# The last head of a product-key memory layer, worked in two halves of the tokens

## The diff under test

The gather of the last head is no longer done in 32 chunks of 770 columns but in 64 half chunks: first all 32 table chunks for tokens 384 to 768, then all 32 for tokens 0 to 383, each half with a PSUM bank of its own. The rings hold eight half chunks each in place of four whole ones; the eight spread buffers now hold half chunks. The attention of the head before runs in the first 32 half steps. The attention of the finished half of the last head runs at fixed steps of the second 32, and its layer-norm statistics too. The other half's attention stands between the taps of the first half's FIR. The last head's causal masks are added by matmuls of the identity with the mask, which start the scores' sum in PSUM; VectorE then takes maxima, and ScalarE exponentials, straight from PSUM. The halves come in the order 1, 0. In the experts, the last four second-layer units are scaled and rectified by VectorE in place of ScalarE, the first half's output product stands ahead of the last two units, and the table load ahead of the gate's exponential stands after two rectifications instead of before them.

```diff
+PARTS = ((384, FLAT), (0, 384))
+NHALF = 4 * CH
+LM_MASK_AT, LM_KEYS_AT, LM_VALUES_AT, LM_TURN_AT, LM_OUT_AT = 34, 36, 38, 46, 51
+LM_MAX_AT, LM_RES_AT, LM_STATS_AT = 39, 53, 56
+LM_VS_AT, LM_EXP_AT, LM_PTS_AT = 40, 42, 48
+KV_AT = 33
+TOT_K, TB_K, PT_K, PV_K = 1, 3, 4, 7
...
+            def spread_half(k):
+                c, (lo, hi) = k % (2 * CH), PARTS[k // (2 * CH)]
+                sp.wait_ge(s.dp_ready, BEFORE + k + 1)
...
+                sp.dma_start(sp_sb[:, k % NS, 0:hi - lo], src[:, lo:hi].unsqueeze(0).broadcast_to([NK, 2, hi - lo])
...
+            def add_half(k):
...
+                tt(dh_sb[:, k % (2 * ND), 0:n], sp_sb[:, k % NS, 0:n], s0r[:, LAST % 2, lo:lo + n], ALU.add).then_inc(s.dp_ready, 1)
...
+            for k in range(NHALF):
+                exps_half(k)
+                if k < 2 * CH:
+                    attend(LAST - 1, k)
...
-            for a in range(2):
-                values_out(H - 1, a, TAIL_VW[a])
-            prob_exps(H - 1, 0)
-            prob_exps(H - 1, 1)
-            probs_out(H - 1, 0, TAIL_BANK[0])
             preload_sqrt(5)
-            probs_out(H - 1, 1, TAIL_BANK[1])
             deviation_rq(0)
+            preload_exp(6)
             turned_in(0)
+            last_values_out(1)
+            last_exps(1)
+            preload_sqrt(7)
             residual_out(0)
...
-            preload_exp(6)
-            for u in range(3):
-                rectify(u, 1)
+            rectify(0, 1)
+            rectify(1, 1)
+            preload_exp(8)
+            rectify(2, 1)
...
-            for u in range(EP, 2 * EP):
-                rectify(u, 1)
...
+            for k in range(NHALF):
+                weigh_half(k)
+                if k == 0:
+                    normed_kv(LAST - 1)
+                if k < 2 * CH:
+                    attend(LAST - 1, k)
+                if k == KV_AT:
+                    last_kv(0)
+                if k == LM_MAX_AT:
+                    last_max(0)
+                if k == LM_RES_AT:
+                    last_sums(0)
+                    last_residual(0)
+                if k == LM_STATS_AT:
+                    stats_rq(0)
+
             norm_rq(0)
+            last_kv(1)
             shifted_in(0)
-            prob_sums(H - 1, 1)
-            to_residual(H - 1, 1, TAIL_BANK[1])
-            dve.wait_ge(s.res_att, 2 * H + 1)
+            last_max(1)
+            last_probs_out(1)
+            last_sums(1)
+            last_residual(1)
             stats_rq(1)
...
+            for u in range(EP):
+                gated(u)
+            scaled(4)
+            scaled(5)
+            gated(4)
+            gated(5)
+            finished(0)
+            for u in (6, 7):
+                scaled(u)
+                gated(u)
+            finished(1)
...
+            def gather_half(k):
...
+                last = mm(ps[:, 5 - i, 0:n], tab_sb[:, c // GRP, c % GRP], wh_sb[:, k % (2 * NW), 0:n], start=(c == 0), stop=(c == 2 * CH - 1))
+                last.then_inc(s.w_used, 1)
...
+            def last_mask(i):
...
+                mm(ps[:, q, 0:2 * TILE], ident, mask0.unsqueeze(1).broadcast_to([TILE, 2, TILE]), start=True, stop=False)
+                mm(ps[0:n1, q + 1, 0:2 * T], ident[0:n1, 0:n1], mask1.unsqueeze(1).broadcast_to([n1, 2, T]), start=True, stop=False)
...
-            for a in range(2):
-                key_scores(H - 1, a, TAIL_BANK[a])
-                values(H - 1, a, TAIL_VW[a])
-            keep_busy(1, 4)
-            for a in range(2):
-                turn_probs(H - 1, a, TAIL_BANK[a])
-                output(H - 1, a, TAIL_BANK[a])
-            keep_busy(2, 4)
+            queries(LAST - 1, 0)
+            for k in range(NHALF):
+                gather_half(k)
+                if k < 2 * CH:
+                    attend(LAST - 1, k)
+                if k == Z_AT:
+                    turn_z(LAST)
+                for at, step in ((LM_MASK_AT, last_mask), (LM_KEYS_AT, last_keys), (LM_VALUES_AT, last_values), (LM_TURN_AT, last_turn),
+                                 (LM_OUT_AT, last_output)):
+                    if k == at:
+                        step(0)
+            last_mask(1)
             normed_turned(0)
-            totals(0)
+            last_keys(1)
+            last_values(1)
             pe.wait_ge(s.fir_w, 1)
-            filtered(0, {TURN_K: lambda: totals_out(0)})
+            filtered(0, {TOT_K: lambda: totals(0), TB_K: lambda: totals_out(0), PT_K: lambda: last_turn(1), PV_K: lambda: last_output(1)})
             normed_turned(1)
             totals(1)
...
-            for u in range(EP, 2 * EP):
-                layer2(u)
+            layer2(4)
+            layer2(5)
             experts_out(0)
+            layer2(6)
+            layer2(7)
             experts_out(1)
```

More of the change, by code:

```diff
@@ L371, in _ @@
             store_second(0)
-            for h in range(H):
+            def spread_half(k):
+                c, (lo, hi) = k % (2 * CH), PARTS[k // (2 * CH)]
+                sp.wait_ge(s.dp_ready, BEFORE + k + 1)
+                src = s1d.rearrange("a p n -> (a p) n")[LAST * NK + 2 * c:LAST * NK + 2 * c + 2]
+                sp.dma_start(sp_sb[:, k % NS, 0:hi - lo], src[:, lo:hi].unsqueeze(0).broadcast_to([NK, 2, hi - lo])
+                             ).then_inc(sp_in[k % NS], 16)
+            for h in range(LAST):
                 for c in range(2 * CH):
@@ L389, in _ @@
                         expert_weights(c // 6)
-            for a, (lo, hi) in enumerate(HALF_T):
-                sp.wait_ge(s.out_ready, a + 1)
+            for k in range(NHALF):
+                spread_half(k)
+                if k < 8 and k % 2 == 0:
+                    next_table(LAST, NTG // 2 + k // 2)
+                if k == Z_STORE_AT:
+                    store_z(LAST)
+                if k == Z_LOAD_AT:
+                    spread_z(LAST)
+            for i in range(2):
+                lo, hi = HALF_T[1 - i]
+                sp.wait_ge(s.out_ready, i + 1)
                 sp.dma_start(out[:, lo:hi], rest[:, lo:hi]).then_inc(s.out_done, 16)
@@ L504, in add @@
                 tt(d_sb[:, c % ND], sp_sb[:, c % NS], s0r[:, h % 2], ALU.add).then_inc(s.dp_ready, 1)
-            for h in range(H):
+            def add_half(k):
+                n = PARTS[k // (2 * CH)][1] - PARTS[k // (2 * CH)][0]
+                lo = PARTS[k // (2 * CH)][0]
+                pool.wait_ge(sp_in[k % NS], 16 * (LAST * (2 * CH // NS) + k // NS + 1))
+                if k < 2 * ND:
+                    pool.wait_ge(s.w_ready, 2 * ND + 2 * (BEFORE - ND + k // 2 + 1))
+                else:
+                    pool.wait_ge(s.w_ready, 2 * BEFORE + k + 1)
+                if k == 0:
+                    pool.wait_ge(s.s0_out, 2 * H)
+                tt(dh_sb[:, k % (2 * ND), 0:n], sp_sb[:, k % NS, 0:n], s0r[:, LAST % 2, lo:lo + n], ALU.add).then_inc(s.dp_ready, 1)
+            for h in range(LAST):
                 for c in range(2 * CH):
                     add(h, c)
+            for k in range(NHALF):
+                add_half(k)
             pool.wait_ge(s.s1_stored, 16 * (H // 2))
@@ new lines, in last_exps @@
+            def last_exps(i):
+                act.wait_ge(s.nm_ready, 2 * LAST + i + 1)
+                q = TAIL_BANK[i]
+                for b in range(2):
+                    at = 2 * (1 - i) + b
+                    nc.scalar.activation(a0[:, at], ps[:, q, b * TILE:(b + 1) * TILE], ACT.Exp, bias=amax[:, 0, at:at + 1],
+                                         accum_out=asum[:, 0, at:at + 1])
+                    last = nc.scalar.activation(a1[:, at], ps[0:T - TILE, q + 1, b * T:(b + 1) * T], ACT.Exp,
+                                                bias=amax[0:T - TILE, 1, at:at + 1], accum_out=asum[0:T - TILE, 1, at:at + 1])
+                last.then_inc(s.p_exp, 1)
@@ new lines, in _, with turned_in @@
+            for k in range(NHALF):
+                exps_half(k)
+                if k < 2 * CH:
+                    attend(LAST - 1, k)
+                if k == Z_OUT_AT:
+                    z_out(LAST)
+                for at, step in ((LM_VS_AT, last_values_out), (LM_EXP_AT, last_exps), (LM_PTS_AT, last_probs_out)):
+                    if k == at:
+                        step(0)
+            def turned_in(i):
+                a = 1 - i
+                act.wait_ge(s.lt_turned, 2 * i + 1)
+                if i == 0:
@@ L1119, in prepare, with weigh_half @@
                             first_best(h + 2, k)
-            for h in range(H):
+            def weigh_half(k):
+                n = PARTS[k // (2 * CH)][1] - PARTS[k // (2 * CH)][0]
+                if k < 2 * NW:
+                    dve.wait_ge(s.w_used, BEFORE + k // 2 + 1)
+                else:
+                    dve.wait_ge(s.w_used, NW + BEFORE + k - 2 * NW + 1)
+                dve.wait_ge(s.e_ready, 2 * BEFORE + k + 1)
+                nc.vector.scalar_tensor_tensor(wh_sb[:, k % (2 * NW), 0:n], dh_sb[:, k % (2 * ND), 0:n], 0.0, ps[:, k % 2, 0:n],
```

(101 more changed lines are left out.)

175 lines of the change are left out of this document (114 added, 61 removed).

## What the kernel has to compute

```python
# product-key memory: for each token and head, a softmax over the 16 best of 64 x 64 keys
k = jnp.einsum('bnhk,bnhkd->bnhd', kv_scores, keys_table[ind])
v = jnp.einsum('bnhk,bnhkd->bnhd', kv_scores, values_table[ind])
sim = jnp.where(causal, jnp.einsum('bihd,bjhd->bhij', q, k), neg)
out = jnp.einsum('bhij,bjhd->bhid', jax.nn.softmax(sim, axis=-1), v)
h = h + out.transpose(0, 2, 1, 3).reshape(b, n, HEADS * DIM) @ Wo
# FIR over the past tokens, of layernorm(h)
h_hatt = sum(memory_weights[l] * shifted(x, l) for l in 1..40) + memory_weights[0] * (total - win)
h = h + x @ W1 + h_hatt @ W2 + bias
# experts, of layernorm(h), gated by a softmax of the mean over the batch
h1 = relu(bn(x @ W1[e] + b1)); h2 = relu(bn(h1 @ W2[e] + b2))
h = h + sum over e of w[f, e] * (h2 @ Wo[e] + bo)
```

## The kernel as it stood

| | |
|---|---|
| time, median of 3 runs | 558.83 us (556.79 to 559.03) |
| the profiled execution | 558.46 us, span 556.7 us |
| TensorE busy | 533.9 us, 96% of the span |
| GpSimd busy | 446.2 us, 80% |
| VectorE busy | 426.0 us, 77% |
| ScalarE busy | 380.4 us, 68% |

### One profiled run, no edit

How to read it: one execution, slowest core, us unless ns; L and a number is a source line. 1 busy time by engine, 2 the same in 40 slices (tenths; PEclk the granted TensorE clock), 3 DMA queues, 4 the chain that set the end, 5 groups by cost and what they waited for, 6 DMA issues and landing times.

```text
span 556.7 us, 8494 instructions
## 1 busy us (share of the span) xinstructions
PE 533.9 (96%) x2110; PEld 314.4 (56%) x2110; DVE 426.0 (77%) x1544; ACT 380.4 (68%) x879; POOL 446.2 (80%) x349
## 2 busy tenths in 40 slices
PE   4999799999999999999999999999999999969997
PEld 3557455555565556555655565565556555656552
DVE  3357788979988998999799989988987867653213
ACT  3325476877887869687877787787778686751261
POOL 5830698999999999999999999999999999700000
PEclk9975799999999999999999999999999999978998
DMA  7001987888889989998889899888988987000000
GB/s 242 1 2 57 328 266 283 287 307 307 267 284 282 310 278 305 301 343 308 274 279 308 283 296 286 302 282 278 291 301 277 283 275 246 4 1 1 0 1 14
DMA packets 50017, 125.79 MB, mean 226 GB/s; under 512 B 5760, under 2 KB 6480, under 8 KB 49968
## 3 DMA queue, kind: packets, MB, share of 16 engines
q1 hardware_dynamic: 49680, 124.96, 69.0%
q10 hardware_dynamic: 288, 0.30, 0.2%
HBM read 123.43 MB, written 1.80 MB: 225 GB/s over the span
## 4 chain that ended last, share of the span: by engine, by line
PE 76%; DVE 14%; ACT 5%; issue 3%; POOL 1%; DMA 1%; SPq 0%; DVEq 0%; ACTq 0%; POOLq 0%
PE ps L1423 51%; DVE rings L1047 6%; PE ps L1541 3%; PE ps L1334 2%; ACT ps L701 2%; PE ps L1460 1%; PE ps L1457 1%; PE ps L1490 1%; PE ps L1264 1%; PE ps L1469 1%; PE ps L1576 1%; PE ps L1568 1%; PE ps L1439 1%; PE ps L1607 1%; PE ps L1371 1%
## 5 line engine op out<-in xcount | busy, mean ns | idle before, releaser
L504 POOL TENSOR_TENSOR rings<-sp_sb,s0t 128x770 f32<-128x770 f32 x256 | 420.5, 1695 | 20.4 <-ACT s0t L622 17.7
L1423 PE MATMUL ps<-rings,tab_sb 128*128 128x384 f32 (+1 forms) x1024 | 361.6, 498 | 4.7 <-issue 3.1
L701 ACT ACTIVATE ps<-rings,eps_sb 128x384 f32<-128x384 f32 (+1 forms) x512 | 278.6, 576 | 85.1 <-DVE rings L1047 75.0
L1047 DVE SCALAR_TENSOR_TENSOR rings<-rings,ps 128x384 f32<-128x384 f32 (+1 forms) x512 | 260.3, 549 | 53.2 <-ACT ps L701 45.9
L1423 PEld LDWEIGHTS ps<-rings,tab_sb 128*128 128x128 f32 x1024 | 183.2, 190 | 140.3 <-DVE rings L1047 37.8
L939 DVE MATCH_REPLACE8 zbc<-zbc,kv 128x64 f32<-128x64 f32 x96 | 19.1, 207 | 0.0
L1334 PE MATMUL ps<-m_sb,x 64*128 64x256 f32 x48 | 18.1, 526 | 0.1
L935 DVE MAX8 zbc<-kv 128x8 f32<-128x64 f32 x96 | 15.8, 211 | 2.7 <-ACT kv L592 2.6
L768 ACT ACTIVATE sp_sb<-ps,bn 128x386 f32<-128x386 f32 x16 | 10.4, 669 | 8.9 <-PE ps L1568 4.9
L943 DVE MAX8 zbc<-zbc 128x8 f32<-128x64 f32 x98 | 16.1, 212 | 0.0
L1541 PE MATMUL ps<-s0t 128*128 128x386 f32 x44 | 16.1, 501 | 0.0
(11 more groups left out here) (298 smaller groups left out, 543.5 us busy)
## 6 DMA issues: line engine op xcount, KB each, us to landing
sp_sb<-s1d SPq DMA_DIRECT2D x256, 385.0 KB, 4.5
tab_sb<-in_table SPq DMA_DIRECT2D x64, 256.0 KB, 4.9
zbc<-zd SPq DMA_DIRECT2D x8, 384.5 KB, 5.8
s1d<-s0t SPq DMA_DIRECT2D x4, 385.0 KB, 5.0
s0t<-in_moe_w SPq DMA_DIRECT2D x5, 256.0 KB, 5.3
zbc<-in_pkw SPq DMA_DIRECT2D x1, 256.0 KB, 4.5
wqo_sb<-in_wqo SPq DMA_DIRECT2D x1, 256.0 KB, 4.7
const_sb<-in_const ACTq DMA_DIRECT2D x1, 224.5 KB, 3.7
```

The lines of the kernel that those rows point to most:

```text
L504: tt(d_sb[:, c % ND], sp_sb[:, c % NS], s0r[:, h % 2], ALU.add).then_inc(s.dp_ready, 1)
L701: nc.scalar.activation(ps[:, a, 0:hi - lo], d_sb[:, c % ND, lo:hi], ACT.Exp, bias=eps_sb[:, 2:3]).then_inc(s.e_ready, 1)
L1047: nc.vector.scalar_tensor_tensor(w_sb[:, c % NW, lo:hi], d_sb[:, c % ND, lo:hi], 0.0, ps[:, a, 0:hi - lo], ALU.is_ge, ALU.mult).then_inc(s ...
L1423: last = mm(ps[:, 4 + a, 0:hi - lo], tab_sb[:, c // GRP, c % GRP], w_sb[:, c % NW, lo:hi], start=(c == 0), stop=(c == 2 * CH - 1))
```

## Expected

The prediction took TensorE as the bound where the change acts. From 558.8 us it took 9.2 (gather's end to second FIR) and 2.7 (experts), added 5 for the gather, and gave 552.0 us, range 546.5 to 557.5.

## Timing with the edit

Slower: a run takes 1.4% more time than it did.

The changed kernel took 565.25 us (median of 10, 562.33 to 570.7) beside 557.73 us for the one before (median of 10): the ratio is 1.0143, 95% interval 1.0115 to 1.0172. It is slower. The ratio is formed from runs in the faster of the two states that executions fall into, so it is not quite that of the two medians. The profiled execution took 565.65 us, its span is 563.8 us, 7.1 us more than before. From here on, the lengths of stretches are what is compared: the times of one kernel vary by several us (562.33 us at a mean granted clock of 0.970, 570.7 us at 0.955 for the changed one), while the last gather itself ran at a granted clock of 1.00 in the profiles shown. A granted clock of 1.00 is 2.4 GHz, one of 0.50 is 1.2 GHz.

A forecast was written before the change was run, and what follows sets the result against it.

The forecast's parts named there:

- half steps and handovers: Last gather in 64 half steps, previous head's attention within 32, handovers in half the time: 1.5 us allowed.
- What bounds the gather: Where the change acts, TensorE is the bound; its matmuls wait for VectorE 5.3 us in all, never above 0.6 at once.
- The own half's matmuls: In the last gather, one half's masks, keys, values, turn and output add about 3.5 us of TensorE.
- the strongest way to the other side: GpSimd pays a fixed cost twice, handovers stall every engine, gather grows over 12 us: 560 us; slower given 0.07.
- From the gather's end to the second FIR: Serial chain after the last gather: about 18 us instead of 27.3, so 9.2 us less.
- The expert part: Behind the second FIR: 1.28 us table load leaves the chain, four expert layers shrink from 4.49 to about 3: 2.7 less.
- The sum: Whole kernel: 558.8 - 9.2 - 2.7 + 5 = 552 us; faster by over 0.5% given 0.81.

## Review

### Why the prediction was wrong

**The main cause.** The changed kernel is 1.43% slower (1.15 to 1.72%) because the last head's gather grew by 13.4 us (51.6 to 65.0 us in the profiles), while the attention behind it shrank by 8.9 us. The forecast had 5 us for that growth, 3.5 us for the last head's own matmuls and 1.5 us for the half steps and handovers, and the second of these terms failed: it measured about 8.9 us. The other 4.1 us between the two profiles lie behind the second FIR, where the forecast had 2.7 us less and TensorE's granted clock was 0.50 for 13.7 us, where it had been so for 3.4 us.

**What bounds the gather.** The prediction said TensorE, since its waits for VectorE came to 5.3 us in the last head's stretch and never above 0.6 us at once. That was right for the kernel before: TensorE was busy for all 51.5 us. But it was read as a property of the gather, to which only TensorE's new work has to be added, and those waits were a sign of how little VectorE had in hand. In the trace of before, VectorE had finished a piece of weights 1.0 us on average before TensorE began on it (0.1 to 2.3 us over the 64 pieces, where a whole chunk of two pieces took TensorE 1.6 us), and for 16 of the 64 it was 0.4 us or less. In the changed kernel it was 0.4 us or less for 39 of 64, TensorE's weight loads waited 18.0 us for VectorE, up to 1.5 us at once, and TensorE was idle for 5.4 us.

**The own half's matmuls, forecast as 3.5 us.** TensorE's chain and timeline in the changed kernel give 1.08 us for the masks (0.43 and 0.65), 1.30 for the keys, 0.83 for the values, 0.46 for the turn (the transposition of the probabilities) and 0.86 for the output: 4.5 us. The term was a little under-sized. The gather's own matmuls cost 4.1 us more too (44.8 us busy before, 48.95 after); the rest of the growth is idle time, 5.4 us where there was none (the two busy times overlap by some tenths of a us).

**The half steps and handovers, forecast as 1.5 us.** This is the step that failed. That the handovers would have half the time was seen rightly, but 13.4 us less the 4.5 us of matmuls leaves 8.9 us for it, and the early table loads were not in the sum at all. Built up piece by piece from the kernel before, half chunks with the table loads placed later cost 1.9 us (gather 51.1 to 53.0 us, from first to last matmul's start); issuing those loads at half steps 0, 2, 4 and 6, as the change does, cost 4.0 us more (57.0), since the loads wait for TensorE to leave the table, once for 4.8 us, and hold up the spread transfers behind them in the queue; packing the attention of the head before into 32 half steps cost 2.3 us (59.3); the last head's own half cost 5.4 us (64.7), of which 4.5 us are matmuls.

**These costs lie beside each other, not behind each other.** Taken away from the changed kernel, the early table loads together with 32 of GpSimd's 64 adds (made in pairs) gave back 0.1 us of the gather; a third PSUM bank between the exponentials and the weighing gave back 1.9 us; all three together 1.8 us. What is left after that is the order of each engine's own work: TensorE's key scores, then VectorE's mask and maxima, then the weighing that stands behind them in VectorE's queue, and TensorE has nothing left meanwhile. With all three taken away TensorE still sits idle for 4.3 us, nearly all of it at five attention steps: 0.86 us behind VectorE's masks and maxima for each half of the head before, 0.71 behind ScalarE's copy of queries, and 0.94 and 0.59 behind the exponentials and the copies of transposed probabilities of the last head's own half. At the masks the reason is that the key scores come two half steps ahead where they came two whole chunks ahead: VectorE stood still for them for 0.91 and 0.96 us, where it had been 0.17 us and nothing. With half chunks and the later table loads alone, where the head before's steps lie twice as far apart, VectorE doesn't wait at these masks and TensorE is idle for 1.0 us in all. For the last head's own steps the reading rests on the trace: no kernel with these further apart was timed. The Trainium skill, PSUM — Partial Sum Buffer, section "Engine vs sequencer instructions", says that the queues of ScalarE, VectorE and GpSimd are strictly first in, first out; the trace agrees, since a weighing whose input was ready followed the attention step ahead of it in the place looked at (0.47 us of weighing right behind the maxima, at 441.26 us).

**GpSimd, the strongest way to the other side.** The prediction named its doubled fixed cost, with stalls of all engines, as the way to 560 us. The gather did grow by over 12 us, and by such stalls, but the fixed cost was not what caused it. Whole adds followed each other in 1.643 us (49.3 us for 30), half adds in 0.895 us (57.3 us for 64), so that an instruction's fixed part is 2 x 0.895 - 1.643 = 0.15 us, some 4.7 us for 32 more. But with the adds paired the changed gather stayed as long (64.6 and 64.7 us): GpSimd only waited longer for the rings, 10.6 us in place of 4.9.

**From the gather's end to the second FIR.** Forecast 18 us instead of 27.3; measured 18.4. The count was right, the waits for one table load of 1.28 us and for the exponentials included. What it didn't name is the clock. In the kernel before TensorE's granted clock was 0.50 from 494.4 to 504.6 us, within that stretch, and two groups of value products took 2.0 us each, where such a group takes 0.87 us in the changed kernel's gather at 1.00; in the changed kernel the clock stayed at 1.00 throughout the stretch. So at least 2.3 of the 27.3 us, an estimate from these rows, were the clock's and not the chain's: that part of the gain came by luck.

**The expert part.** Forecast 2.7 us less, 1.28 us for a table load that leaves the chain and about 1.5 us for four expert layers, 4.49 us "paced by ScalarE"; measured 4.1 us more. The second reading was wrong. In those 4.49 us TensorE was busy without a gap, ScalarE waited for it (2.2 us at once), and the granted clock was 0.50 from 542.2 to 545.6 us; at 1.00 the same eight matmuls took 3.0 us. The table load had cost TensorE 0.6 us of idle time. Alone on the kernel before, with the clock at 1.00, the new expert part made the stretch behind the second FIR 2.4 us shorter (41.3 to 38.95 us): 1.5 us are the clock, some 0.9 us the new order, and the time, a ratio of 0.9979 (0.9945 to 1.0012), doesn't settle it. In the changed kernel TensorE's granted clock was 0.50 for 13.7 us from 540.6 us on, and the second half's layers and the first output product took 2.87 us in place of 1.49 three times over and 5.59 in place of 3.53: 6.2 us. With the old expert part in the changed kernel the clock fell in the same stretch, for 13.7 us too. Why it fell is open; the gather's loss doesn't depend on it, since the granted clock was 1.00 throughout the gather.

**The sum.** 13.4 - 8.9 + 4.1 us, less 1.5 us by which the part in front happened to be shorter, is the 7.1 us between the two spans. Against the forecast, 8.4 us of the miss lie in the gather, 6.8 us behind the second FIR and 0.3 us between them; the part in front gave 1.5 us back.

### What to carry to other kernels

A pipeline that is bound by one engine stays so only as long as the engines ahead of it have a lead; when work is packed in at twice the rate, ask for each step how long the engine that does it keeps the bounding engine's next input behind it, and compare that with the lead in the ring, not with the mean load. Before a row's length is read as the pace of another engine, look at the granted clock there: the 4.49 us of eight matmuls were 3.0 us at the higher one. Moving a serial tail into a full pipeline is worth the tail less what the pipeline grows by, and here the second was larger than the first. When several causes are seen in a trace, add them one at a time from the fast kernel and take them away one at a time from the slow one: here the first gave 4.0 us to a cause that the second gave nothing.

### What the runs showed of the hardware

TensorE's granted clock fell to 1.2 GHz at about 541 us in the changed kernel although the records, in which the ends of matmuls are modelled, show it busy for the whole 5.00 us before and for all of the low stretch (columns as in the windows above):

```profile
535.00:540.00 5.00, 5.00 (x28) 3.35 (x29) 1.41 (x6) 3.51 (x6) 0.00 (x0) 1.00 0.01 3
540.00:545.00 5.00, 5.00 (x11) 2.21 (x10) 0.00 (x0) 2.96 (x6) 0.00 (x0) 0.56 0.00 0
545.00:550.00 5.00, 5.00 (x12) 2.87 (x11) 2.55 (x5) 0.02 (x1) 0.00 (x0) 0.50 0.00 0
```

The granted clock also fell to 0.50 in the last 26 us of ten of the eleven profiled kernels, the kernel before among them, for 3.4 to 17.1 us. And in all six in which the last head's attention follows the gather it fell to 0.50 behind the gather, at 492 to 504 us, for 6.8 to 13.7 us; in the five with the order of the change it stayed at 1.00 there. In the kernel before, TensorE had sat idle for 1.7 us until 493.5 us, waiting for ScalarE's exponentials, just before it fell.

A queue of transfers that stands still behind one semaphore costs the transfers behind it as well: in the kernel with half chunks alone one table load that waited 4.8 us kept the spreads back, and GpSimd stood still for one of them for 2.7 us. With the loads issued later the gather was 4.0 us shorter.
